# A twelve-stage decoder on eight cores: latent stage reordered, two weight packs loaded later, raw-query products moved ahead of the recurrence

## The chip, the cores and the metric

The kernel runs on the 8 cores of one Trainium2 chip, each core on its own sequence of 128 rows by 128 columns. Each core has TensorE (matrix products into PSUM), VectorE, ScalarE, GpSimd and SyncE (which issues most DMAs here). The cores share no data. The metric is the device time in us of the slowest core.

## The reference

Twelve residual steps, each on the layer norm of the running `x`:

```python
x = x + _L0_attn_ref(_layernorm(x), ...)      # latent attention with rotary tables (stage L0a)
x = x + _L0_xattn_ref(_layernorm(x), ctx, ctx, ...)
x = x + _L0_ffn_ref(...)                      # hinge network
x = x + _L1_attn_ref(...)                     # phase memory
x = x + _L1_xattn_ref(..., ctx, ...)
x = x + _L1_ffn_ref(...)                      # ternary weights, 8-bit activations
x = x + _L2_attn_ref(...)                     # recurrence, 128 steps of tanh(x_t + h @ Wh.T)
x = x + _L2_xattn_ref(..., ctx, ...)
x = x + _L2_ffn_ref(...)                      # 8 experts, top 2
x = x + _L3_attn_ref(...)                     # windowed attention
x = x + _L3_xattn_ref(..., ctx, ctx, ...)
x = x + _L3_ffn_ref(...)
```

In the latent attention the values go through two small matrices in a row, so the kernel multiplies these first (`mixed`, `joined`) and adds a constant `value_bias`, made of two biases and the same matrices, through the output product.

## The kernel before, in words

One core holds its whole 128 by 128 `x` as one tile (`residual`). Every stage is a Python function that appends one program per engine; the engines run these programs in the order in which they are written, and wait for each other by counting semaphores: `pe_done`, `act_done`, `vec_done`, `pool_done`. There is no loop on the chip and no scheduler: what stands first in the code of an engine runs first. The order of TensorE's products is thus set by hand.

Weights lie in packs, one DMA each. SyncE issues x, C, context, R, L0, V0, rows, X0, L1, X1, L2, L3, M2 in this order at the very start; ScalarE issues Q and U. L3 (2433 KB) and M2 (2248 KB) are the largest.

Where TensorE has to wait it is given products of zeros, the fillers (`fill`, line 229, 128 by 512 columns; `fill_columns`, line 235, 320 columns), whose numbers stand in the table `FILLS`. Their results are never read.

The latent stage (`latent_stage`, stage L0a): layer norm, query and key products (lines 710, 711), `mixed` (713), the turned context (716), four rotary products each of 4 row parts (699), `joined` (727), the values (731), the map (736), masks (386, 390), scores (749, 405), the shift by the lowest score (416), sums and weighing (423, 429), then `bias` (761 and 763, eight products of one column), the residual (766), a bias row (768), the value bias (770), the keys of the next stage (543) and the output (773). VectorE multiplies the rotary products with tables in four rows (639), and ends with `resultT` (486). The next layer norm begins with line 199.

The recurrence (`recurrence`, stage L2a) follows the ternary network, whose new residual VectorE writes in line 1324. A step is 4 products (1450) on TensorE, a tanh on ScalarE (1430), and two fillers (235) behind the products; at some steps another product stands in the place of the fillers: `raw_query_step` places there what the query of the next attention needs (`centred`, `residualT` and others).

The experts (`experts_ffn`, stage L2f) put a bias into a bank of PSUM (1668) before each expert's product (1684); six banks serve eight experts, so the biases of the last two wait until VectorE has read the first two results.

Of the kernel before, what the change touches and what calls it, by code (L numbers as in the profile page):

```python
# [18 lines left out]
ALU = mybir.AluOpType  # L19
# [8 lines left out]
LAT = 32  # L28
# [20 lines left out]
    "U": [("lat_k", 128), ("l2o", LAT), ("wv", D), ("v_b", 1)],  # L49
# [9 lines left out]
    "L2": [("wi", D), ("wh", D), ("ih_b", D), ("xq", D), ("xk", D), ("xo", D)],  # L59
    "M2": [("wg", EXPERTS), ("experts", EXPERTS * 2 * EH), ("wo", 2 * D), ("bo", D), ("priority", EXPERTS)],  # L60
    "L3": [("sq", D), ("sk", D), ("sv", D), ("so", D), ("sparse", T), ("centre", D)] + CROSS +
# [8 lines left out]
FILLS = dict(rstd=1, scaled=1, start=9, norm=7, lines=3, mask=3, q=2, score0=0, score1=0, score2=0, turn0=0, turn1=0,  # L70
# [24 lines left out]
def build(nc, packs, rows_dram, x_dram, ctx_dram, out_dram, order):  # L95
    with ExitStack() as stack:
# [507 lines left out]
        def latent_stage():  # L604
# [11 lines left out]
            k_bank, context_bank, mixed_bank = psum[:, 7, 0:128], psum[:, 4, 0:128], psum[:, 5, 0:LAT]  # L616
            joined_banks, value_bank, map_bank = psum[:, ROUNDS:2 * ROUNDS, 256:256 + LAT], psum[:, 4, 384:512], bank(0)
            bias_bank = psum[:, 5, 0:1]
# [29 lines left out]
            def scalar(act):  # L648
# [9 lines left out]
                act.wait_ge(pe_done, P.after(f"{s}.q"))  # L658
                act.activation(qk[0], q_bank, ACT.Identity, bias=W("Q", "q_b")).then_inc(act_done, A.step(f"{s}.q"))
                act.wait_ge(pe_done, P.after(f"{s}.mixed"))  # L660
                act.copy(mixed, mixed_bank).then_inc(act_done, A.step(f"{s}.mixed"))
                act.wait_ge(pe_done, P.after("contextT"))
                act.copy(contextT[:], context_bank).then_inc(act_done, A.step("contextT"))
                act.wait_ge(pe_done, P.after(f"{s}.joined"))
                act.copy(joined.rearrange("p (g c) -> p g c", g=ROUNDS), joined_banks).then_inc(
                    act_done, A.step(f"{s}.joined"))
                act.wait_ge(pe_done, P.after(f"{s}.v"))
# [10 lines left out]
                act.wait_ge(pe_done, P.after(f"{s}.bias"))  # L678
                act.activation(value_bias, bias_bank, ACT.Identity, bias=W("Q", "l2o_b")).then_inc(
                    act_done, A.step(f"{s}.value_bias"))  # L680
# [22 lines left out]
            def tensor(pe):  # L703
# [3 lines left out]
                ln_tensor(pe, s, 0)  # L707
                pe.wait_ge(loaded["Q"], 16)
                pe.wait_ge(vec_done, V.after(f"{s}.xnT"))
                pe.matmul(q_bank, W("Q", "wq"), normedT, start=True, stop=True).then_inc(pe_done, P.step(f"{s}.q"))  # L710
                pe.matmul(k_bank, W("Q", "wk"), normedT, start=True, stop=True).then_inc(pe_done, P.step(f"{s}.k"))
                pe.wait_ge(loaded["U"], 16)
                pe.matmul(mixed_bank, W("U", "lat_k"), W("U", "l2o"), start=True, stop=True).then_inc(
                    pe_done, P.step(f"{s}.mixed"))
                pe.wait_ge(loaded["ctx"], 16)
                pe.transpose(context_bank, context[:], ident).then_inc(pe_done, P.step("contextT"))
                pe.wait_ge(loaded["R"], 16)
# [3 lines left out]
                pe.wait_ge(vec_done, V.after(f"{s}.k"))  # L721
# [3 lines left out]
                for g in range(ROUNDS):  # L725
                    part = slice(LAT * g, LAT * g + LAT)
                    last = pe.matmul(joined_banks[:, g], W("U", "wv", part=part), mixed[part], start=True, stop=True,
                                     skip_group_check=True)
                last.then_inc(pe_done, P.step(f"{s}.joined"))
                pe.wait_ge(act_done, A.after(f"{s}.joined"))  # L730
# [28 lines left out]
                for g in range(ROUNDS):  # L759
                    part = slice(LAT * g, LAT * g + LAT)  # L760
# [133 lines left out]

        def raw_query_step(pe, s, t, states):

            if t == 72:
                pe.matmul(bank(0, 128), W("L3", "centre"), W("L2", "xq"), start=True, stop=True).then_inc(
                    pe_done, P.step(f"{s}.centred"))
            elif t == 80:  # L900
# [1066 lines left out]
```

## Time and profile before

| | |
|---|---|
| Median of 3 runs | 214.59 us (213.16, 214.59, 216.05) |
| The profiled execution | 215.98 us |
| Its span, core 7 (slowest) | 214.2 us |
| Spans of the 8 cores | 211.4 to 214.2 us |
| TensorE busy | 196.3 us (92%), 2498 products |
| VectorE, ScalarE, GpSimd busy | 99.3, 83.5, 28.2 us |
| DMA | 9.00 MB in 2191 packets, nearly all in the first 33 us |

The profile shows one execution. Times of events count from the start of the core's span. The busy time of TensorE includes the fillers. The granted clock (PEclk) is the share of TensorE's full clock that the throttle lets through. A row of the timeline reads: start, length, engine, line, operation, tiles, shape, count, and in brackets the idle time of the engine ahead of it and what ended it.

### The profile page before, as it was taken

Reading aid. Unit: us, or ns where it says so; the run is one execution under the profiler, and the core shown is the slowest. Engines: PE = TensorE matmul, PEld = TensorE weight load, DVE = VectorE, ACT = ScalarE, POOL = GpSimd, SP = SyncE. Lnnn points to the kernel's source line nnn. Section 1 sums busy time; section 2 is a strip of 40 time slices with the busy share of each in tenths; the row PEclk is TensorE's granted clock in tenths of the full one; section 3 lists DMA queues with packets and bytes.
Section 4 is the critical chain, followed back from the end, with each engine's and each line's share of the span. In section 5 each row is a group of like instructions: output and inputs, shape, how many; then the busy total and the mean of one; then the engine's idle time right before and its main releaser. Section 6 shows DMA issues by size and latency. Waiting matters only on the chain.

```text
span 214.2 us, 5757 instructions; the slowest of 8 cores (211.4 to 214.2 us)
## 1 busy us (share of the span) xinstructions
PE 196.3 (92%) x2498; PEld 103.8 (48%) x2498; DVE 99.3 (46%) x282; ACT 83.5 (39%) x295; POOL 28.2 (13%) x69
## 2 busy tenths in 40 slices
PE   8897999999989789999999999999999998998983
PEld 2746737677448333333334333334474373853531
DVE  2365115455662760810521999100524964437564
ACT  4224334598115563333232333333455441418230
POOL 5001106609610000100000100000210000200000
PEclk9999669999999999999999999999999999999999
DMA  4999960000000000000000000000000000000000
GB/s 116 269 316 333 340 235 3 3 0 3 0 0 3 0 0 3 3 3 0 3 3 3 2 5 3 3 0 3 5 3 0 0 0 3 0 3 0 0 0 14
DMA packets 2191, 9.00 MB, mean 42 GB/s; under 512 B 243, under 2 KB 1267, under 8 KB 1779
## 3 DMA queue, kind: packets, MB, share of 16 engines
q1 hardware_dynamic: 1878, 8.36, 12.3%
q8 instruction: 19, 0.31, 0.6%
q10 hardware_dynamic: 288, 0.28, 0.4%
q14 instruction: 6, 0.05, 0.1%
HBM read 8.58 MB, written 0.07 MB: 40 GB/s over the span
## 4 chain that ended last, share of the span: by engine, by line
PE 79%; DVE 11%; issue 4%; ACT 3%; POOL 2%; DVEq 0%; POOLq 0%
PE psum L235 16%; PE psum L1450 14%; PE psum L229 9%; PE psum L416 5%; PE psum L1684 3%; PE psum L423 3%; PE psum L396 2%; PE psum L429 2%; PE psum L264 1%; DVE lowest L471 1%; PE psum L241 1%; PE psum L1694 1%; PE psum L249 1%; PE psum L390 1%; PE psum L1668 1%
## 5 line engine op out<-in xcount | busy, mean ns | idle before, releaser
L235 PE MATMUL psum<-zeros 128*32 128x320 bf16 x244 | 52.7, 297 | 0.0
L1430 ACT ACTIVATE scratch<-psum 128x1 f32<-128x1 f32 x128 | 21.9, 171 | 48.4 <-PE psum L1450 47.8
L1450 PEld LDWEIGHTS psum<-scratch,weights_L 128*32 128x32 f32 x1016 | 20.0, 108 | 42.5 <-ACT scratch L1430 41.5
L229 PE MATMUL psum<-zeros 128*128 128x512 bf16 x133 | 36.9, 410 | 1.0 <-DVE zeros L621 1.0
L1450 PE MATMUL psum<-scratch,weights_L 128*32 128x1 f32 x1016 | 30.8, 181 | 2.0
L229 PEld LDWEIGHTS psum<-zeros 128*128 128x128 bf16 x133 | 13.2, 105 | 15.8 <-issue 4.9
L447 ACT ACTIVATE probs<-psum 128x512 f32<-128x512 f32 x20 | 11.0, 598 | 21.2 <-PE psum L416 21.2
L185 ACT ACT_TABLE_LOAD x12 | 15.4, 1283 | 1.8 <-PEq L1963 1.6
L471 DVE TENSOR_REDUCE lowest<-psum 128x4 f32<-128x512 f32 x20 | 12.5, 683 | 5.8 <-PE psum L396 4.1
L235 PEld LDWEIGHTS psum<-zeros 128*32 128x32 bf16 x244 | 15.1, 96 | 0.0
L416 PE MATMUL psum<-minus,lowest 128*128 128x128 bf16 x160 | 11.0, 220 | 1.4 <-POOL lowest L461 1.4
L573 POOL TENSOR_TENSOR key_blocks_L<-keysT_L,weights_C 128x512 f32<-128x512 f32 x4 | 4.2, 1039 | 53.0 <-DVE keysT_L L560 29.6
L416 PEld LDWEIGHTS psum<-minus,lowest 128*128 128x128 bf16 x160 | 9.0, 98 | 3.4 <-POOL lowest L461 2.3
L459 POOL CAST lowest<-lowest 128x4 bf16<-128x4 f32 x15 | 2.8, 188 | 51.5 <-DVE lowest L471 50.3
L423 PE MATMUL psum<-probs,sum_blocks 128*32 128x128 f32 x160 | 8.6, 276 | 1.1 <-issue 1.1
L216 ACT ACTIVATE log_var<-moments,ln_eps 128x1 f32<-128x1 f32 x11 | 3.2, 294 | 15.8 <-DVE moments L201 15.4
L1684 PE MATMUL psum<-weights_M,normedT_padded 128*128 128x512 f32 x16 | 7.6, 611 | 0.0
L340 ACT ACTIVATE probs<-psum,lowest 128x128 f32<-128x128 f32 x16 | 5.6, 379 | 3.4 <-DVE lowest L354 3.4
L486 DVE TENSOR_TENSOR resultT<-psum,inversesT 128x128 f32<-128x128 f32 x4 | 1.2, 292 | 12.3 <-ACT inversesT L481 12.3
L199 DVE BATCH_NORM_STATS2 stats<-psum 128x6 f32<-128x128 f32 x9 | 2.7, 299 | 8.5 <-PE psum L773 2.9
L923 DVE COPY raw_qT<-psum 128x120 f32<-128x120 f32 x1 | 0.3, 281 | 13.1 <-PE psum L910 13.1
L205 DVE TENSOR_SCALAR normed<-psum,moments,rstd 128x128 f32<-128x128 f32 x9 | 3.7, 410 | 4.6 <-ACT rstd L218 4.6
(412 smaller groups left out, 296.9 us busy)
## 6 DMA issues: line engine op xcount, KB each, us to landing
weights_L<-in_L SPq DMA_DIRECT2D x1, 2433.0 KB, 20.1
weights_M<-in_M SPq DMA_DIRECT2D x1, 2248.0 KB, 25.8
weights_X<-in_X SPq DMA_DIRECT2D x1, 1089.0 KB, 12.1
weights_L<-in_L SPq DMA_DIRECT2D x1, 613.0 KB, 8.5
weights_X<-in_X SPq DMA_DIRECT2D x1, 463.0 KB, 7.3
weights_L<-in_L SPq DMA_DIRECT2D x1, 384.0 KB, 13.1
weights_R<-in_R SPq DMA_DIRECT2D x1, 256.0 KB, 5.2
weights_L<-in_L SPq DMA_DIRECT2D x1, 192.0 KB, 5.4
```

What stands on the lines that cost most here:

```text
L185: act.preload_act_table_set(name)
L229: pe.matmul(target, zeros16[:], over_slots(zeros16[:])[:, 0:target.shape[-1] // T], start=True, stop=True)
L235: pe.matmul(psum[32 * j:32 * j + 32, n, 0:5 * 64], zeros16[:, 0:32], zeros16[:, 0:64].unsqueeze(1).broadcast_to([128, 5, 64]), start=True, ...
L340: last = act.activation(probs[:, g, j], score_bank(g, j), ACT.Exp, bias=lowest[:, h:h + 1], scale=-1.0, accum_out=sums[:, h:h + 1])
L396: pe.matmul(bank(g), query[part], keys[part].rearrange("p j k -> p (j k)"), start=not filled, stop=True, skip_group_check=True).then_inc(p ...
L416: last = pe.matmul(scores_of(g)[:, j], lowest16[:, part, h:h + 1].broadcast_to([128, T]), minus16[:], start=False, stop=part == 1, skip_gr ...
L423: last = pe.matmul(psum[LAT * j:LAT * j + LAT, 2, 0:128], sum_blocks[:, LAT * g:LAT * g + LAT], probs[:, g, j], start=first, stop=g == ROU ...
L447: act.activation(probs[:, g].rearrange("p j k -> p (j k)"), bank(TURNED[g]), ACT.Exp, scale=-1.0).then_inc(act_done, A.step(f"{s}.exp{g}"))
L471: vec.tensor_reduce(lowest[:, SLOTS * g:SLOTS * g + SLOTS], slots(bank(g)), AXIS_X, ALU.min).then_inc(vec_done, V.step(f"{s}.lowest{g}"))
L1430: act.activation(states[:, t:t + 1], bank(2)[:, t:t + 1], ACT.Tanh).then_inc(state_made, 1)
L1450: last = pe.matmul(psum[32 * j:32 * j + 32, 2, t:t + 1], W("L2", "wh", 32 * j, 32), states[:, t - 1:t], start=False, stop=True, skip_group ...
L1684: pe.matmul(hidden_bank(e), normedT, W("M2", "experts", e * 2 * EH, 2 * EH), start=False, stop=True).then_inc(pe_done, P.step(f"{s}.hidden ...
```

## The change

1. In the latent stage `mixed` stands first, with a filler behind it; `joined` and the value bias stand right behind query and key, ahead of the rotary products. The eight one-column products become one product with 128 columns of stationary weights (pack U holds `l2o` four times side by side for it) and four small ones. Two fillers of 256 columns stand ahead of the value product. ScalarE's copies follow the new order.
2. SyncE waits for the transposed layer norm of the third stage (`L0f.xnT`) before it issues L3 and M2. The matrix `centre` moves from L3 to L2.
3. The residual, `residualT` and `centred` products leave steps 72, 80 and 116 of the recurrence and stand ahead of its layer norm, where three fillers stay of seven; VectorE takes two of them over right after the transposed norm.
4. In the experts all eight biases get a bank of their own: that of the seventh stands ahead of the gating logits, that of the eighth ahead of the sixth expert's product.

```diff
-    "U": [("lat_k", 128), ("l2o", LAT), ("wv", D), ("v_b", 1)],
+    "U": [("lat_k", 128), ("l2o", ROUNDS * LAT), ("wv", D), ("v_b", 1)],
...
-FILLS = dict(rstd=1, scaled=1, start=9, norm=7, lines=3, mask=3, q=2, score0=0, score1=0, score2=0, turn0=0, turn1=0,
+FILLS = dict(turned=1, ropes=2, recurrence=3, rstd=1, scaled=1, start=9, norm=7, lines=3, mask=3, q=2, score0=0, score1=0, score2=0, turn0=0, turn1=0,
...
+                pe.matmul(bias_bank, W("U", "l2o"), W("Q", "k_lat_b"), start=True, stop=False, skip_group_check=True)
+                for g in range(ROUNDS):
+                    part = slice(LAT * g, LAT * g + LAT)
+                    pe.matmul(bias_bank[part], mixed[part], W("U", "v_b", part=part), start=False, stop=True,
+                              skip_group_check=True)
...
-                for g in range(ROUNDS):
-                    part = slice(LAT * g, LAT * g + LAT)
-                    pe.matmul(bias_bank[part], W("U", "l2o"), W("Q", "k_lat_b"), start=True, stop=False,
-                              skip_group_check=True)
-                    last = pe.matmul(bias_bank[part], mixed[part], W("U", "v_b", part=part), start=False, stop=True,
-                                     skip_group_check=True)
-                last.then_inc(pe_done, P.step(f"{s}.bias"))
...
+        def raw_query_products(pe, s, n):
+
+            pe.wait_ge(vec_done, V.after("L1f.out"))
+            pe.matmul(out_bank(n), ident, residual[:], start=True, stop=False)
+            pe.matmul(bank(5, 128), residual[:], ident, start=True, stop=True)
+            pe.matmul(bank(4, 128), W("L2", "centre"), W("L2", "xq"), start=True, stop=True).then_inc(
+                pe_done, P.step(f"{s}.centred"))
...
-                ln_tensor(pe, s)
+                raw_query_products(pe, "L2x", n)
+                ln_tensor(pe, s, FILLS["recurrence"])
...
-            joined_bank = [bank(6, 128), bank(3, 128)]
+            joined_bank = [bank(0, 128), bank(1, 128)]
...
-            hidden_bank = lambda e: bank((0, 1, 2, 3, 4, 5)[e % 6])
+            hidden_bank = lambda e: bank((0, 1, 2, 3, 4, 5, 7, 6)[e])
...
                 bias(5)
+                pe.wait_ge(act_done, A.after(f"{s}.residual"))
+                bias(6)
...
-                    if e >= 6:
-                        pe.wait_ge(vec_done, V.after(f"{s}.gated{e - 6}"))
-                        bias(e)
+                    if e == 5:
+                        pe.wait_ge(vec_done, V.after(f"{s}.less"))
+                        bias(7)
...
-                for p in ("X0", "L1", "X1", "L2", "L3", "M2"):
+                for p in ("X0", "L1", "X1", "L2"):
+                    sync.dma_start(weights[p][:], packs[p]).then_inc(loaded[p], 16)
+                sync.wait_ge(vec_done, V.after("L0f.xnT"))
+                for p in ("L3", "M2"):
                     sync.dma_start(weights[p][:], packs[p]).then_inc(loaded[p], 16)
```

The front of the latent stage on TensorE, before, from the transposed layer norm to the values:

```order
L241 MATMUL psum<-weights_C,normed 128x128
L710 MATMUL psum<-normedT_padded,weights_Q 128x128
L711 MATMUL psum<-normedT_padded,weights_Q 128x128
L713 MATMUL psum<-weights_U 128x32
L716 MATMUL psum<-weights_C,context 128x128
L699 MATMUL psum<-scratch,weights_R 128x128 x16
L727 MATMUL psum<-scratch,weights_U 128x32 x4
L731 MATMUL psum<-scratch,normedT_padded 128x128
```

The same place of the changed kernel (line 707 is `mixed`, 712 and 714 query and key, 718 `joined`, 720 and 723 the value bias, 726 the context, 697 the rotary products, 736 the values):

```order
L241 MATMUL psum<-weights_C,normed 128x128
L707 MATMUL psum<-weights_U 128x32
L229 MATMUL psum<-zeros 128x512
L712 MATMUL psum<-normedT_padded,weights_Q 128x128
L714 MATMUL psum<-normedT_padded,weights_Q 128x128
L718 MATMUL psum<-scratch,weights_U 128x32 x4
L720 MATMUL psum<-weights_Q,weights_U 128x1
L723 MATMUL psum<-weights_U,scratch 32x1 x4
L726 MATMUL psum<-weights_C,context 128x128
L697 MATMUL psum<-scratch,weights_R 128x128 x16
L229 MATMUL psum<-zeros 128x256 x2
L736 MATMUL psum<-scratch,normedT_padded 128x128
```

`joined` and the value bias moved from behind the rotary products and from the tail to ahead of the rotary products, and three fillers came in.

The tail of the latent stage on TensorE, before, from the last weighing products to the output (lines 761 and 763 stand four times in turn):

```order
L429 MATMUL psum<-probs,values_self 32x128 x4
L761 MATMUL psum<-weights_Q,weights_U 32x1
L763 MATMUL psum<-weights_U,scratch 32x1
...
L766 MATMUL psum<-residual,weights_C 128x128
L768 MATMUL psum<-rows,ones 128x128
L770 MATMUL psum<-weights_V,small 128x128
L543 MATMUL psum<-contextT,weights_X 128x128
L773 MATMUL psum<-weights_V,resultT 128x128
```

The same place of the changed kernel:

```order
L429 MATMUL psum<-probs,values_self 32x128 x4
L764 MATMUL psum<-residual,weights_C 128x128
L766 MATMUL psum<-rows,ones 128x128
L768 MATMUL psum<-weights_V,small 128x128
L543 MATMUL psum<-contextT,weights_X 128x128
L771 MATMUL psum<-weights_V,resultT 128x128
```

The eight one-column products are gone from between the weighing and the residual product.

The head of the recurrence on TensorE, before, from the last product of the ternary network to the input products:

```order
L1375 MATMUL psum<-ternary_L,scratch 128x128 x4
L229 MATMUL psum<-zeros 128x512 x7
L241 MATMUL psum<-weights_C,normed 128x128
L229 MATMUL psum<-zeros 128x512
L1443 MATMUL psum<-normedT_padded,weights_L 128x128
```

The same place of the changed kernel:

```order
L1374 MATMUL psum<-ternary_L,scratch 128x128 x4
L908 MATMUL psum<-residual,weights_C 128x128
L909 MATMUL psum<-weights_C,residual 128x128
L910 MATMUL psum<-weights_L 128x128
L229 MATMUL psum<-zeros 128x512 x3
L241 MATMUL psum<-weights_C,normed 128x128
L229 MATMUL psum<-zeros 128x512
L1444 MATMUL psum<-normedT_padded,weights_L 128x128
```

Three products (residual, `residualT`, `centred`) came in from the steps, and four of seven fillers left.

## Rows read from the trace of the kernel before

**Rows 1.** The cores: span and mean granted TensorE clock.

```profile
core 0: 213.8 us, clock 0.976
core 1: 211.5 us, clock 0.984
...
core 4: 212.8 us, clock 0.997
...
core 7: 214.2 us, clock 0.984
```

**Rows 2.** The chain of waits of core 7, by engine.

```profile
PE 79%; DVE 11%; issue 4%; ACT 3%; POOL 2%; DVEq 0%; POOLq 0%
```

**Rows 3.** Start of second and third layer norm: core 1, core 0, core 7.

```profile
24.97 0.30 DVE L199 BATCH_NORM_STATS2 stats<-psum 128x6 f32<-128x128 f32 x1 [1.94 <-PE psum L773]
36.73 0.30 DVE L199 BATCH_NORM_STATS2 stats<-psum 128x6 f32<-128x128 f32 x1 [0.58 <-PE psum L886]
25.57 0.30 DVE L199 BATCH_NORM_STATS2 stats<-psum 128x6 f32<-128x128 f32 x1 [1.94 <-PE psum L773]
38.96 0.30 DVE L199 BATCH_NORM_STATS2 stats<-psum 128x6 f32<-128x128 f32 x1 [0.58 <-PE psum L886]
25.57 0.30 DVE L199 BATCH_NORM_STATS2 stats<-psum 128x6 f32<-128x128 f32 x1 [2.92 <-PE psum L773]
39.42 0.30 DVE L199 BATCH_NORM_STATS2 stats<-psum 128x6 f32<-128x128 f32 x1 [0.58 <-PE psum L886]
```

**Rows 4.** Core 7: stretch, length, busy us (count) by engine, granted clock, DMA share, GB/s.

```profile
20.00:22.00 2.00, 0.94 (x21) 0.63 (x19) 0.00 (x0) 0.34 (x2) 0.00 (x0) 1.00 1.00 331
22.00:26.00 4.00, 4.00 (x25) 3.34 (x24) 0.69 (x3) 0.88 (x3) 0.34 (x1) 0.66 1.01 338
26.00:30.00 4.00, 3.99 (x10) 1.50 (x10) 0.49 (x2) 2.16 (x8) 0.69 (x1) 0.50 0.88 296
```

**Rows 5.** The same view of core 1.

```profile
8.00:15.00 7.00, 6.62 (x52) 3.48 (x53) 3.51 (x5) 1.42 (x4) 0.00 (x0) 0.54 0.96 293
26.00:30.00 4.00, 3.56 (x35) 1.87 (x37) 1.26 (x4) 1.72 (x7) 0.30 (x1) 1.00 0.94 319
```

**Rows 6.** Timeline of core 7, end of the latent stage.

```profile
21.17 0.31 PE L423 MATMUL psum<-probs,sum_blocks 128*32 128x128 f32 x3 [1.06 <-issue]
...
21.43 0.20 PE L761 MATMUL psum<-weights_Q,weights_U 128*32 128x1 f32 x2
...
22.35 0.29 DVE L486 TENSOR_TENSOR resultT<-psum,inversesT 128x128 f32<-128x128 f32 x1 [2.93 <-ACT inversesT L481]
...
22.78 0.49 PE L766 MATMUL psum<-residual,weights_C 128*128 128x128 f32 x2
```

**Rows 7.** Timeline of core 1, the residual product there.

```profile
23.17 0.49 PE L766 MATMUL psum<-residual,weights_C 128*128 128x128 f32 x2
```

**Rows 8.** Timeline of core 7, second pair of VectorE's rotary rows.

```profile
11.06 1.41 DVE L639 SCALAR_TENSOR_TENSOR scratch<-psum,weights_Q,weights_L 128x512 f32<-128x512 f32 x2 [0.84 <-ACT values_self L669]
```

**Rows 9.** DMA issues of core 7: KB, us from issue to landing; pack L3.

```profile
weights_L<-in_L SPq DMA_DIRECT2D x1, 2433.0 KB, 20.1
```

**Rows 10.** Timeline of core 7, head of the recurrence.

```profile
77.55 1.67 PE L229 MATMUL psum<-zeros 128*128 128x512 bf16 x7
...
77.75 0.35 DVE L1324 SCALAR_TENSOR_TENSOR residual<-psum,small,residual 128x128 f32<-128x128 f32 x1 [0.38 <-PE psum L1375]
...
79.65 0.33 PE L241 MATMUL psum<-weights_C,normed 128*128 128x128 f32 x1 [0.42 <-DVE normed L205]
```

**Rows 11.** Timeline of core 7: tanh ahead of step 72, and behind it.

```profile
121.41 0.17 ACT L1430 ACTIVATE scratch<-psum 128x1 f32<-128x1 f32 x1 [0.36 <-PE psum L1450]
...
122.00 0.17 ACT L1430 ACTIVATE scratch<-psum 128x1 f32<-128x1 f32 x1 [0.42 <-PE psum L1450]
```

**Rows 12.** Timeline of core 7, experts: a bias product and the next expert's.

```profile
169.51 0.39 PE L1668 MATMUL psum<-scratch,ones 3*128 3x512 bf16 x1
...
169.82 1.13 PE L1684 MATMUL psum<-weights_M,normedT_padded 128*128 128x512 f32 x2
```

More of the change, by code:

```diff
@@ L707, in tensor @@
                 ln_tensor(pe, s, 0)
+                pe.wait_ge(loaded["U"], 16)
+                pe.matmul(mixed_bank, W("U", "lat_k"), W("U", "l2o", 0, LAT), start=True, stop=True).then_inc(
+                    pe_done, P.step(f"{s}.mixed"))
+                fill(pe, bank(4), FILLS["turned"])
                 pe.wait_ge(loaded["Q"], 16)
                 pe.wait_ge(vec_done, V.after(f"{s}.xnT"))
-                pe.matmul(q_bank, W("Q", "wq"), normedT, start=True, stop=True).then_inc(pe_done, P.step(f"{s}.q"))
+                pe.matmul(first_q_bank, W("Q", "wq"), normedT, start=True, stop=True).then_inc(
+                    pe_done, P.step(f"{s}.q"))
                 pe.matmul(k_bank, W("Q", "wk"), normedT, start=True, stop=True).then_inc(pe_done, P.step(f"{s}.k"))
-                pe.wait_ge(loaded["U"], 16)
-                pe.matmul(mixed_bank, W("U", "lat_k"), W("U", "l2o"), start=True, stop=True).then_inc(
-                    pe_done, P.step(f"{s}.mixed"))
+                pe.wait_ge(act_done, A.after(f"{s}.mixed"))
+                for g in range(ROUNDS):
+                    part = slice(LAT * g, LAT * g + LAT)
+                    pe.matmul(joined_banks[:, g], W("U", "wv", part=part), mixed[part], start=True, stop=True,
+                              skip_group_check=True)
+                pe.matmul(bias_bank, W("U", "l2o"), W("Q", "k_lat_b"), start=True, stop=False, skip_group_check=True)
+                for g in range(ROUNDS):
+                    part = slice(LAT * g, LAT * g + LAT)
+                    pe.matmul(bias_bank[part], mixed[part], W("U", "v_b", part=part), start=False, stop=True,
+                              skip_group_check=True)
                 pe.wait_ge(loaded["ctx"], 16)
                 pe.transpose(context_bank, context[:], ident).then_inc(pe_done, P.step("contextT"))
+                pe.wait_ge(vec_done, V.after(f"{s}.k"))
                 pe.wait_ge(loaded["R"], 16)
@@ L724, in tensor @@
                 rope(pe, "k_swap")
-                for g in range(ROUNDS):
-                    part = slice(LAT * g, LAT * g + LAT)
-                    last = pe.matmul(joined_banks[:, g], W("U", "wv", part=part), mixed[part], start=True, stop=True,
-                                     skip_group_check=True)
-                last.then_inc(pe_done, P.step(f"{s}.joined"))
-                pe.wait_ge(act_done, A.after(f"{s}.joined"))
+                fill(pe, bank(6)[:, 256:512], FILLS["ropes"])
                 pe.matmul(value_bank, normedT, joined, start=True, stop=True, skip_group_check=True).then_inc(
@@ L895, in raw_query_step @@
         def raw_query_step(pe, s, t, states):
[L897 to L900, printed above, removed]
-                pe.wait_ge(vec_done, V.after("L3.weight_scales"))
-                pe.matmul(bank(3, 128), residual[:], ident, start=True, stop=True).then_inc(
-                    pe_done, P.step(f"{s}.residualT"))
-            elif t == 112:
-                pe.wait_ge(vec_done, V.after(f"{s}.residualT"))
+            if t == 112:
+                pe.wait_ge(vec_done, V.after("means.mean_values"))
                 pe.matmul(raw_bank, centred[:], residualT[:], start=True, stop=False, skip_group_check=True)
-            elif t == 116:
-                pe.matmul(out_bank(stage_of["L2a"]), ident, residual[:], start=True, stop=False)
             elif t == RAW_AT:
```

42 lines of the change are left out of this document (19 added, 23 removed).

## The prediction

> **What bounds the kernel now.** I read the span and granted clock of every core first, since the slowest core is the time. The profiled execution took 215.98 us, its slowest core 7 spans 214.2 us [rows 1], so 1.8 us lie around the span. That execution stands 1.39 us above the median of the runs shown (214.59), and 2.82 above the lowest (213.16). The reader should see two things in the list of cores: they do not end together (core 1 at 211.5, core 7 at 214.2), and a higher mean clock does not go with an earlier end (core 4 at 0.997 ends at 212.8).
>
> Second, the chain of waits of core 7: 79% of its span is TensorE [rows 2], so what leaves TensorE's queue in a stage where it ends last is worth its own duration, unless something else ends right behind it.
>
> Third, the start of the second and third layer norm (the L199 row of each stage) on three cores. From the second to the third, core 1 needs 36.73 - 24.97 = 11.76 us, core 0 needs 38.96 - 25.57 = 13.39, core 7 needs 39.42 - 25.57 = 13.85 [rows 3]. So the cores spread in the first 40 us, and I look there for the cause. The busy time by stretch names it: core 7 runs at a granted clock of 0.66 from 22 to 26 us and at 0.50 (1.2 of 2.4 GHz) from 26 to 30 [rows 4]; core 1 has 1.00 in the latter stretch and had its low clock earlier, 0.54 from 8 to 15 us, inside the latent stage [rows 5]. What TensorE of core 7 did before its clock fell: it was busy 0.94 of the 2.00 us from 20 to 22 [rows 4], because it stood 1.06 us inside the weighing products with nothing in the profile to wait for, and then went through the value-bias products, each with one column, from 21.43 to 22.78 [rows 6].
>
> **The change, part by part.**
>
> The value bias leaves the tail of the latent stage. Before, eight products stand between the weighing products and the residual product. On core 7 the first starts at 21.43, among the last weighing products, and the residual product at 22.78: 1.35 us, of which the first 0.1 overlaps weighing [rows 6], so I take 1.25. Does something else end right behind? The result that the last product of the stage waits for is ready at 22.35 + 0.29 = 22.64 [rows 6]. Without the bias the four products from residual to key product start at 21.53; on core 1, at full clock, residual to the next layer norm takes 24.97 - 23.17 = 1.80 [rows 3, 7], and a stage's last product with its way to VectorE shows as 0.58 of idle ahead of a layer norm [rows 3]. So the last product would be reached at 21.53 + 1.80 - 0.58 = 22.75, just after the result. TensorE stays last, and the whole 1.25 goes. Bounds: 1.35, and 1.0 if the result ends last by a little.
>
> The same work is added at the front of the stage: one wide product, four small ones, the joined products and a filler ahead of the rotary products, in TensorE's wait for pack R; pack U grows by 96 columns ahead of R. VectorE now idles 0.84 us before its second pair of rotary rows for the ScalarE copy of the values [rows 8]; that copy comes earlier with the joined products, but two new fillers and the copies of joined, value bias and context now stand ahead of it. Gain at most 0.84, loss at most the same small products laid open (1.25). The cover is the wait for R; where R is there early, they lie open. I take 0 and keep -0.4 to +0.4 for the range, as the loss needs R early and the gain needs it late.
>
> The low clock after the tail. If TensorE is no longer nearly idle from 20 to 23 us, its clock need not fall there. What that fall costs core 7 is 13.85 - 11.76 = 2.09 in the second stage [rows 3], and in the tail 25.57 - 22.78 = 2.79 against 1.80 on core 1, 0.99 [rows 3, 6, 7]: 3.08 together. Core 0 pays 13.39 - 11.76 = 1.63. I take it that both disappear, since the one-column products are replaced at once by full ones. Lower end: nothing disappears.
>
> The 1.06 us stand itself: the row shows only that no wait of the program explains it, while the DMA share is 1.00 [rows 4, 6]; late instructions would look like that. Pack L3 (2433 KB, 20.1 us from issue to landing [rows 9]) and M2 leave the queue until the third stage, but the packs ahead of them still fill it at that time. I count 0; upper end of the gain 1.06. The Trainium skill (Runtime: NRT & Kernel Launch, Instruction fetch mechanics) says that instructions come in 16 KiB blocks over a DMA queue of the sequencer's own and that crossing a block is mostly hidden; by that page the stand would be no fetch and there would be nothing to gain or lose here. The trace has 1.06 us standing inside one run of equal products, and the measurement decides that something is not hidden.
>
> Later loading costs nothing if nobody waits: both packs need about 15 us at the 331 GB/s of [rows 4] (4.7 MB), starting near 37 us, and the first reader of L3 comes in the recurrence, after 79.65 [rows 10]. Only the output DMA stands behind the new wait on SyncE's queue.
>
> The recurrence. Three of five special products leave the steps and a filler takes their place. A normal step has ScalarE idle 0.36 before its tanh, a step with such a product 0.42 [rows 11]: 3 x 0.06 = 0.18 gained. Ahead of the recurrence three products and three fillers replace seven fillers, and they wait for the new residual: 77.75 + 0.35 = 78.10 [rows 10]. The seven took 1.67, 0.24 each; six such from 78.10 end at 79.54, before the transpose starts at 79.65: cost 0. Were each product as long as the 0.49 of the residual product's row [rows 6], the end would be 78.10 + 1.47 + 0.72 = 80.29, a loss of 0.64. I take 0, the fillers' row being the nearer in kind: nothing waits between the six. VectorE's two extra copies follow the transposed copy and have the first eight steps as cover.
>
> The experts. A bias product between expert products costs 169.82 - 169.51 = 0.31 [rows 12]. Of the two that stand there one moves ahead of the gating logits. If it hides there, 0.31 is gained; if it delays the logits and with them VectorE's routing, up to 0.31 is lost. I take -0.15, as TensorE runs these products without a pause.
>
> **The sum.** On core 7: 214.2 - 1.25 - 3.08 - 0.18 - 0.15 = 209.5; core 0: 213.8 - 1.25 - 1.63 - 0.33 = 210.6; core 1: 211.5 - 1.58 = 209.9; core 4, which has no late fall to lose: 212.8 - 1.58 = 211.2. So core 4 would be the slowest: 211.2 + 1.8 = 213.0 for an execution like the profiled one. An execution like the lowest run (213.16; 1.8 less is 211.4, the end of core 1) has no late fall and gains only 1.58: 211.6. The median lies between the two; I predict **212.3 us**, 2.3 below the median before.
>
> **The rivals.**
> *The late fall stays.* If the stand of 1.06 us alone is what drops the clock, cores 7 and 0 keep their low stretch, and only the path terms go: 214.59 - 1.58 = 213.0. For it: the stand is not removed by anything I can point at. Against: the one-column products took more time than the stand.
> *The clock falls at the head of the recurrence: slower than before.* Four of seven fillers go, and TensorE now stands from the end of the down product until 78.10. In the row of core 7 the clock fell after a stretch where TensorE was half idle; if the thinner stretch before the recurrence does the same on the slowest core, the nearest price is the late fall's 3.08, and 212.3 + 3.1 = 215.4, 0.8 above the median before. It decides only if the slowest core falls; a core like 1 or 7 has 1.3 us or more to spare against core 4. The Trainium skill (TensorE: Matmul & The Clock Gate, Part 1) says that the throttled state is the default and that activity releases it, which speaks against dropping fillers; [rows 4] agrees in direction, with 0.94 of 2.00 busy before the fall.
> *The packs collide with stages three and four.* A stand of 1.06 us once or twice there: 213.4 to 214.4. Against: TensorE issues far fewer instructions per us in those stages than in the weighing.
> *The bias was not on the path.* If the result ends last, only the other terms go, about 214.2. Against: 22.64 for the result, against the last product long after 22.78.
>
> **How the numbers follow.** Chances: forecast 0.60, late fall stays 0.20, recurrence falls 0.10, collision 0.07, bias not on the path 0.03. The forecast's own spread is the 211.6 to 213.0 above with 0.6 either way for front, experts and recurrence. The range 211.0 to 214.2 holds all cases but the recurrence's fall and the edges. Two per cent, about what a measurement of this kernel can tell from no change, is 4.3 us: below 210.3 (all cores near 209.5 and the front gains too) 0.04; above 218.9 (falls in several stages at once) 0.03; within, 0.93.
>
> **What would show it.** Right: no one-column product after the weighing; the second layer norm of every core 1.25 us earlier; a granted clock of 1.00 from 22 to 30 us on all cores; 11.76 us between second and third layer norm everywhere; steps of the three left-out products with 0.36 idle; the expert run shorter by one bias. Wrong: clocks below 1.00 after 22 us, or near 80 us; the rotary rows of VectorE starting later than now; stands of TensorE between 37 and 52 us, while the packs load.

## The result and the profile after

The changed kernel takes 211.44 us (median of 4 runs, 210.63 to 212.03); the kernel before, run beside it, takes 215.32 (213.16 to 216.45). The ratio is 0.989, with a 95% interval of 0.985 to 0.994: faster, by 0.6 to 1.5%, so by less than 2%. Executions more than 1.5% above the fastest of their kernel, or with one half of the chip slower than the other, count in the medians, but not in the ratios and the mean spans, and one profile below (e5) is of such an execution. The prediction of 212.3 is 0.9 above the measured time, and its range holds it, but two of its terms were wrong and the slowest core is another than it named.

The list of cores, after, beside [rows 1]:

```profile
core 0: 207.6 us, clock 1.000
core 1: 210.0 us, clock 1.000
...
core 4: 207.9 us, clock 1.000
...
core 7: 207.4 us, clock 0.997
```

Seven cores end between 207.3 and 207.9; core 1 ends 2.1 later and sets the time (211.83 for this execution, so again 1.8 around the span). In two of the three other executions one core ends at 208.5 or 209.2 with a mean clock of 0.992, as a core whose clock fell does below (e4, e10); of these there is no trace, so falls have become rarer and may not be gone. The chain of waits of core 1 is nearly what that of core 7 was [rows 2]:

```profile
PE 79%; DVE 10%; issue 3%; ACT 3%; DMA 2%; POOL 2%; SPq 0%; DVEq 0%; POOLq 0%
```

Start of second and third layer norm, after, core 1 and then core 7 [rows 3]:

```profile
23.95 0.30 DVE L199 BATCH_NORM_STATS2 stats<-psum 128x6 f32<-128x128 f32 x1 [0.87 <-PE psum L771]
35.71 0.30 DVE L199 BATCH_NORM_STATS2 stats<-psum 128x6 f32<-128x128 f32 x1 [0.58 <-PE psum L884]
21.29 0.30 DVE L199 BATCH_NORM_STATS2 stats<-psum 128x6 f32<-128x128 f32 x1 [0.87 <-PE psum L771]
33.04 0.30 DVE L199 BATCH_NORM_STATS2 stats<-psum 128x6 f32<-128x128 f32 x1 [0.58 <-PE psum L884]
```

Both need 11.75 to 11.76 for the second stage; core 7 needed 13.85. But core 7 also reaches the second norm 4.28 earlier than before (25.57), where the terms on its path foretold 2.24 (1.25 for the bias, 0.99 of the low clock); 1.06 more is the stand, which is gone, and the last 0.98 is about what the front gives: the values' product starts at 9.29 instead of 10.16, as the rotary products take 1.47 instead of 2.09. The stretches of core 7, after, beside [rows 4]; columns as there:

```profile
8.00:15.00 7.00, 6.57 (x112) 3.94 (x104) 4.40 (x7) 1.50 (x6) 0.14 (x1) 1.00 0.94 309
20.00:22.00 2.00, 2.00 (x13) 1.57 (x14) 0.77 (x3) 0.55 (x3) 0.42 (x1) 1.00 0.00 0
22.00:26.00 4.00, 3.56 (x24) 1.71 (x26) 1.05 (x3) 2.00 (x8) 0.62 (x1) 1.00 0.00 0
26.00:30.00 4.00, 3.63 (x81) 2.97 (x76) 2.86 (x6) 1.96 (x4) 2.55 (x10) 1.00 0.00 0
```

The granted clock stays at 1.00 from 8 to 30 us, TensorE is busy all of 20 to 22 (0.94 of 2.00 before), and the DMA share there is 0 where it was 1.00. From 8 to 15 us, five cores had 0.54 to 0.56 before ([rows 5] is one of them); after, none is below 1.00.

The tail of the latent stage on core 7, after [rows 6]:

```profile
19.48 0.49 PE L764 MATMUL psum<-residual,weights_C 128*128 128x128 f32 x2
...
20.12 0.29 DVE L486 TENSOR_TENSOR resultT<-psum,inversesT 128x128 f32<-128x128 f32 x1 [1.49 <-ACT inversesT L481]
...
20.86 0.39 PE L771 MATMUL psum<-weights_V,resultT 128*128 128x128 f32 x2
```

The residual product follows the weighing; the result is ready at 20.41, the last product waits only for TensorE and starts at 20.86, and residual to norm takes 21.29 - 19.48 = 1.81, the 1.80 of core 1 before.

The slowest core, core 1, is slow at the front. Its TensorE, after, then the values' product on core 7:

```profile
5.59 0.47 PE L241 MATMUL psum<-weights_C,normed 128*128 128x128 f32 x1 [0.59 <-DMA weights_C<-in_C]
...
9.37 2.09 PE L697 MATMUL psum<-scratch,weights_R 32*128 32x128 f32 x32
...
11.79 0.63 PE L736 MATMUL psum<-scratch,normedT_padded 128*128 128x128 f32 x2
...
9.29 0.39 PE L736 MATMUL psum<-scratch,normedT_padded 128*128 128x128 f32 x2
```

It stands 0.59 us before pack C, and its products then run at the durations of half clock: 0.63 for the values against 0.39, 2.09 for the rotary products against 1.47 on core 7, until some 13 us. The reader should note that the clock column shows 1.00 for core 1 from 6 to 13 us all the same: no fall is recorded there, and the durations say that the clock had not risen yet. Only the durations tell. The stand before pack C is not enough for this: core 2 stands longer, and its products take 0.39 all the same, since its clock had risen within the nine fillers at the start (3.40 us for them, 4.02 on core 1). Core 2:

```profile
5.24 0.33 PE L241 MATMUL psum<-weights_C,normed 128*128 128x128 f32 x1 [0.86 <-DMA weights_C<-in_C]
```

Late loading, after, core 1 [rows 9]; L3 lands at 49 us, M2 at 55:

```profile
weights_L<-in_L SPq DMA_DIRECT2D x1, 2369.0 KB, 10.8
weights_M<-in_M SPq DMA_DIRECT2D x1, 2248.0 KB, 16.6
```

The second pair of rotary rows starts without idle time on core 7 (0.84 before) [rows 8]; then, both on core 1, the head of the recurrence [rows 10] and a tanh that used to follow a special product [rows 11]:

```profile
10.08 1.41 DVE L639 SCALAR_TENSOR_TENSOR scratch<-psum,weights_Q,weights_L 128x512 f32<-128x512 f32 x2
```

```profile
74.53 0.46 PE L908 MATMUL psum<-residual,weights_C 128*128 128x128 f32 x2 [0.54 <-DVE residual L1323]
...
75.92 0.33 PE L241 MATMUL psum<-weights_C,normed 128*128 128x128 f32 x1
...
118.17 0.17 ACT L1430 ACTIVATE scratch<-psum 128x1 f32<-128x1 f32 x1 [0.36 <-PE psum L1451]
```

### The profile page after: what moved, and what is told of

Its sections match the earlier page's. It is cut to its first block, busy times and chain, and to the rows that moved or that the text cites. A ratio compares the mean times of both kernels' runs of the same rounds, so it can differ in the third digit from the quotient of the medians.

```text
span 210.0 us, 5756 instructions; the slowest of 8 cores (207.3 to 210.0 us)
## 1 busy us (share of the span) xinstructions
PE 193.5 (92%) x2497; PEld 102.3 (49%) x2497; DVE 99.3 (47%) x282; ACT 83.4 (40%) x295; POOL 28.2 (13%) x69
## 4 chain that ended last, share of the span: by engine, by line
PE 79%; DVE 10%; issue 3%; ACT 3%; DMA 2%; POOL 2%; SPq 0%; DVEq 0%; POOLq 0%
PE psum L235 16%; PE psum L1451 14%; PE psum L229 7%; PE psum L416 5%; PE psum L1688 3%; PE psum L423 2%; PE psum L396 2%; DMA weights_C<-in_C 2%; PE psum L429 2%; PE psum L264 1%; DVE lowest L471 1%; PE psum L1698 1%; PE psum L241 1%; PE psum L249 1%; PE psum L1670 1%
## 5 line engine op out<-in xcount | busy, mean ns | idle before, releaser
L235 PE MATMUL psum<-zeros 128*32 128x320 bf16 x250 | 54.0, 297 | 0.0
L229 PE MATMUL psum<-zeros 128*128 128x512 bf16 x132 | 35.8, 399 | 1.0 <-DVE zeros L621 1.0
```

The source lines that it names most:

```text
L229: pe.matmul(target, zeros16[:], over_slots(zeros16[:])[:, 0:target.shape[-1] // T], start=True, stop=True)
L235: pe.matmul(psum[32 * j:32 * j + 32, n, 0:5 * 64], zeros16[:, 0:32], zeros16[:, 0:64].unsqueeze(1).broadcast_to([128, 5, 64]), start=True, ...
```

## The experiments

In what follows a core falls when its granted clock drops to about half, early (at the front) or late (in the tail); it rises late when its clock is still low behind the fillers at the start. The stand is idle time of TensorE in the weighing that the profile puts down to no wait.

The theory after the result: the clock has two places to fall, TensorE's wait for pack R (low from 8 to 15 us) and the one-column products of the tail (low from 22 to 30 us), and the change closes both. In the kernel before, six cores run at full clock when they come to the wait for R: the five that wait 1.00 to 1.50 us fall, core 2 with 0.49 does not. Core 5, whose rotary products then take 2.09 instead of 1.47:

```profile
7.85 2.09 PE L699 MATMUL psum<-scratch,weights_R 32*128 32x128 f32 x32 [1.50 <-DMA weights_R<-in_R]
```

The rival: the later loading did it, by taking away the stand in the weighing.

The time is that of the slowest of eight cores, and cores fall by chance, so I read two more things beside it: the mean span of all cores over the runs, and the clock by core. The mean span was 207.9 for the changed kernel, and for the kernel before, in the four groups of runs (e1 to e4, e5 to e8, e9 to e11, e12), 210.8, 211.4, 210.9 and 210.8. The changed kernel was not timed beside e1 to e12, so a difference from its 207.9 that is no larger than the 0.6 between these groups is weak evidence.

| kernel | median us | ratio to before (95%) | mean span |
|---|---|---|---|
| e1_loads_early | 211.57 | 0.984 (0.980 to 0.987) | 208.5 |
| e2_loads_late_alone | 213.24 | 0.990 (0.986 to 0.995) | 209.7 |
| e3_no_fillers | 211.90 | 0.985 (0.981 to 0.989) | 208.9 |
| e4_bias_in_tail | 212.46 | 0.986 (0.982 to 0.989) | 209.0 |
| e5_filled_wait | 216.19 | 0.997 (0.992 to 1.003) | 210.7 |
| e6_filled_and_late | 212.32 | 0.986 (0.981 to 0.991) | 209.2 |
| e7_start11 | 210.39 | 0.978 (0.974 to 0.982) | 207.9 |
| e8_c_first | 215.19 | 1.000 (0.997 to 1.003) | 212.3 |
| e9_turned_only | 211.70 | 0.983 (0.978 to 0.989) | 208.0 |
| e10_start11_turned_only | 210.88 | 0.980 (0.975 to 0.986) | 208.0 |
| e11_c_and_u | 212.16 | 0.987 (0.981 to 0.992) | 208.3 |
| e12_eight_at_front | 212.51 | 0.990 (0.983 to 0.996) | 209.3 |

**e1_loads_early**

```diff
-                for p in ("X0", "L1", "X1", "L2"):
-                sync.wait_ge(vec_done, V.after("L0f.xnT"))
-                for p in ("L3", "M2"):
+                for p in ("X0", "L1", "X1", "L2", "L3", "M2"):
```

> The changed kernel, but packs L3 and M2 are issued at the start, as in the kernel before; all the rest is changed. Theory (the reordered latent stage alone keeps the clock up, the later loading is worth nothing): median 211.4 within 0.7, second layer norm at 21.3 to 21.7 us on a core whose clock rose by 6.5 us, granted clock 1.00 from there to the end of the kernel, no stand of TensorE above 0.5 us in the weighing. Rival (the later loading took away the stand of 1.06 us, and with it the late fall): the stand of about 1.1 us is back in the weighing on some cores, median 212.4 to 214.5, some core below clock 1.00 between 22 and 30 us.

The time agrees with the theory, the trace with half of the rival. The stand is back on two cores, core 5 (below) and core 6 (0.71):

```profile
20.69 0.27 PE L423 MATMUL psum<-probs,sum_blocks 128*32 128x128 f32 x1 [1.32 <-issue]
...
22.00:26.00 4.00, 3.78 (x22) 2.29 (x20) 1.37 (x5) 2.01 (x9) 1.04 (x1) 1.00 0.97 339
```

Core 5 is the slowest of its execution, but its clock does not fall there: without one-column products a stand of 1.32 us alone did not drop it. The mean span is 208.5 - 207.9 = 0.6 longer without the later loading, no more than the groups differ; in the time nothing of it is seen.

**e2_loads_late_alone**: the kernel before with the opposite of that diff.

> The kernel before with one edit: SyncE waits for the transposed norm of the third stage before it issues L3 and M2. Theory (latent stage alone did it): no change, 214.6 within 1.2, half-clock stretches stay in the latent stage or in the second stage of every core. Rival (later loading did it): the stand of 1.06 to 1.22 us in the weighing is gone on every core, no core falls between 22 and 30 us, median 211.5 to 213.5.

No core stands above 0.3 us in the weighing, so the stand belongs to the early loads. Between the two theories the time lies in the middle: mean span 1.1 below before (0.7 over all twelve executions), which my theory had put at nothing. Five of the eight cores fall at the front as before, and of the other three one still falls in the tail, without a stand ahead of it. That is core 6, 20 to 22 and 22 to 26 us:

```profile
20.00:22.00 2.00, 2.00 (x15) 1.65 (x14) 0.09 (x1) 0.57 (x2) 0.00 (x0) 1.00 0.00 0
22.00:26.00 4.00, 3.62 (x12) 1.34 (x11) 1.09 (x4) 2.21 (x9) 1.04 (x1) 0.59 0.00 0
```

**e3_no_fillers**

```diff
-FILLS = dict(turned=1, ropes=2, recurrence=3, ...
+FILLS = dict(turned=0, ropes=0, recurrence=3, ...
```

> The changed kernel without its three new fillers in the latent stage (one behind mixed, two ahead of the values); order and loads stay changed. Theory (the fillers keep TensorE occupied where the clock used to fall): half-clock stretches between 7 and 15 us come back on several cores, and these pass the second layer norm some 2 to 3.7 us later than 21.4; median 212.5 to 214.5. Rival (the moved products fill the wait for pack R, the fillers are idle weight): no fall, second layer norm at 21.1 to 21.5, median 210.8 to 211.6.

The theory's mechanism holds, though the time moved less than expected: cores 3, 4, 5 and 7 fall again. Start of the second norm on core 3, on core 6 (which keeps its clock), and the stretch from 8 to 15 us of the two:

```profile
23.84 0.30 DVE L199 BATCH_NORM_STATS2 stats<-psum 128x6 f32<-128x128 f32 x1 [0.87 <-PE psum L771]
21.15 0.30 DVE L199 BATCH_NORM_STATS2 stats<-psum 128x6 f32<-128x128 f32 x1 [0.87 <-PE psum L771]
```

```profile
8.00:15.00 7.00, 6.88 (x46) 3.45 (x46) 3.51 (x5) 1.74 (x6) 0.00 (x0) 0.55 0.96 293
8.00:15.00 7.00, 6.31 (x105) 3.70 (x98) 4.54 (x7) 1.35 (x5) 0.19 (x2) 1.00 0.99 299
```

An early fall costs such a core 23.84 - 21.15 = 2.7; cores 5 and 7, whose clock is 0.76 in this stretch, lose less (22.25 and 22.36). Mean span is 1.0 longer than with the fillers, the slowest core hardly later: a core that fell is about as late as the core that rose late.

**e4_bias_in_tail**: the changed kernel with the eight products of one column back behind the weighing, and the copy of `value_bias` behind the inverses, as in the diff of the change.

> The changed kernel with the value bias put back as eight one-column products behind the weighing, and its ScalarE copy behind the inverses; joined, fillers, loads, recurrence and experts stay changed. Theory (the one-column products lie on the path, and drop the clock on some cores): second layer norm 1.25 us later on every core, and on some cores a half-clock stretch between 22 and 30 us that costs 2 to 3 us more; median 212.7 to 215.5. Rival (on the path only, no fall without the stand): every core 1.25 later, clock 1.00, median 212.4 to 213.0. Second rival (the bias hides, or its move cost as much at the front as it gave in the tail): 211.0 to 212.0.

The theory, at its low end: mean span 1.0 longer. Cores whose clock stays up pass the second norm at 21.91 to 22.34, some 0.6 to 0.9 later and not 1.25: the front gets 0.5 back, as the wide and the four small products (7.09 to 7.57 on core 0) are gone from it. Three of eight cores fall in the tail, none with a stand, and though TensorE counts as busy from 20 to 26 us. Core 5:

```profile
22.00:26.00 4.00, 4.00 (x16) 1.84 (x14) 0.89 (x3) 2.53 (x9) 1.04 (x1) 0.62 0.00 0
```

Its second stage takes 35.74 - 22.44 = 13.30 instead of 11.71. So e1 has the stand and no fall, e4 the products and falls: the products drop the clock, on some cores and not on others.

**e5_filled_wait**

```diff
+                fill(pe, bank(0), 3)
                 pe.wait_ge(loaded["R"], 16)
```

> The kernel before with one edit: three fillers of 512 columns stand in TensorE's wait for pack R. Theory (the early fall comes from this wait): the half-clock stretches between 7 and 15 us disappear on nearly all cores, mean span of the cores 0.8 to 1.8 us below that of the kernel before (210.8 by now), while the late falls between 22 and 30 us stay or become more frequent, so that the slowest core and the time hardly move: median 213.5 to 215.5. Rival (the fall has another cause, such as the products of four row parts that follow): early falls stay as frequent, mean span unchanged or 0.2 to 0.6 longer.

As the theory had it, no core is below 1.00 from 8 to 15 us, and the time does not move. The mean span is 0.8 shorter over the 5 of 12 executions that count, but 0.3 longer over all 12, so a gain of it is not shown. Every one of the eight cores now stands in the weighing, for 0.92 to 2.49 us, core 5 longest:

```profile
21.41 0.66 PE L423 MATMUL psum<-probs,sum_blocks 128*32 128x128 f32 x8 [2.49 <-issue]
```

and seven then fall in the tail. In the kernel before, the two cores that stood (2 and 7) were among those that had no early fall [rows 6]. A core that keeps its clock at the front comes to the place of the stand earlier: here at 18.4 to 20.8 us, in the kernel before at 21.5 to 22.8 on the six cores that did not stand or only for 0.17. What it stands for is told further down, under the stand.

**e6_filled_and_late**: the kernel before with the diffs of e5 and e2 together.

> The kernel before with two edits: three fillers in the wait for pack R, and packs L3 and M2 loaded from the third stage on. No work is moved or reshaped. Theory (falls and stand are two separate losses, and add up): early falls gone, stand gone, some short late falls from the one-column products left; mean span 209.0 to 209.6, median 212.3 to 213.2. Rival (the order of the front matters by itself, ScalarE's copies included): mean span 209.6 to 210.2, not better than the later loading alone (209.7).

The theory, in time and mean: 211.4 - 209.2 = 2.2 of mean span, where the two edits alone gave 0.8 and 1.1 (ratios 0.986, 0.997 and 0.990). That is little more than their sum, so that one edit adds to the other's gain is seen in the traces, where the fill alone brings eight stands and both together none, and not in the times. In ratio these few lines give as much as the whole change (0.986 and 0.989). The last 1.3 of mean span (209.2 to 207.9) would be the moved bias (up to 1.25 less 0.5, and the falls it still causes: core 4 here), the recurrence and the experts (0.33); no run separates these.

**e7_start11**: `start=9` becomes `start=11` in the changed kernel.

> The changed kernel with 11 fillers instead of 9 at the start. Theory (what is left of the spread is a core whose clock rises only near 13 us, after TensorE stood 0.6 to 0.9 us before pack C): the late rise disappears, the slowest core falls from 209.6 to 208.0 to 208.6, at 0.2 to 0.5 us more on each core; median 209.9 to 210.6. Rival (the longer start lies on the path, the late rise comes from elsewhere): every core 0.4 to 0.9 us later, median 211.6 to 212.4.

The theory, and the fastest kernel of this study: 210.39 (209.98 to 210.98), ratio 0.978. The changed kernel has 0.989 against its own runs of before; the two were not timed side by side, and their ranges overlap by 0.35 us. The earliest and the latest core:

```profile
core 3: 207.2 us, clock 0.995
...
core 5: 208.5 us, clock 0.999
```

The mean span is that of the changed kernel (207.9); only the spread shrank: the slowest core of a run ends at 208.7 on the mean instead of 209.6, and no core of the profile reaches its second norm after 22.4. In the six executions the only cores to end after 208.5 are three with a mean clock of 0.992, so that falls are left and late rises are not.

**e8_c_first**

```diff
+                act.dma_start(weights["C"][:], packs["C"]).then_inc(loaded["C"], 16)
                 act.dma_start(weights["Q"][:], packs["Q"]).then_inc(loaded["Q"], 16)
...
-                sync.dma_start(weights["C"][:], packs["C"]).then_inc(loaded["C"], 16)
```

> The changed kernel with pack C issued by ScalarE ahead of Q and U, instead of by SyncE behind x. Theory (TensorE stands before C, and the stand makes the late rise): C lands near 3.5 to 4 us, TensorE goes on at 4.7 to 5.0 without a stand, second layer norm 0.2 to 0.6 us earlier on the cores that waited for C, late rises rarer; median 210.0 to 211.0. Rival (Q and U arrive later by as much and take its place as the wait): no change, 211.2 to 211.9.

The rival, far beyond its price. C lands at 2.9 to 3.8 us, but U, now third on ScalarE's queue, lands at 7.3 to 8.4 instead of 4.9 to 5.7, and `mixed`, the first product of the new order, waits for it; core 7:

```profile
8.39 0.63 PE L708 MATMUL psum<-weights_U 128*128 128x32 f32 x2 [3.63 <-DMA weights_U<-in_U]
```

After this stand seven of eight cores fall. All of the gain is gone: the new order stands on U being early.

**e9_turned_only** (`ropes=0`) and **e10_start11_turned_only** (`start=11` as well):

> The changed kernel without the two fillers ahead of the values; the filler behind mixed stays. Theory (the clock is held by what stands in the wait for the transposed norm and pack R, the two later fillers are on TensorE's path for nothing): no fall between 7 and 15 us, second layer norm 0.1 to 0.25 us earlier than in the changed kernel on a core at full clock, mean span 207.7 to 207.9, median 211.1 to 211.5. Rival (these two hold the clock): falls on about half of the cores as without all three fillers, mean span 208.6 to 209.0, median 211.7 to 212.1.

> The changed kernel with 11 fillers at the start and without the two ahead of the values. Theory (the two edits are independent): no fall, no late rise, mean span 207.7 to 207.9, median 210.1 to 210.4. Rival (without the two, falls return): mean span 208.4 to 209.0, median 211.0 to 212.0.

In e9 neither the theory nor the rival is met fully: mean span 208.0, one core falls (core 0, 0.53 from 8 to 15 us, where R landed at 8.0 and TensorE stood 0.48, no longer than core 2 of the kernel before, which kept its clock), the others pass the second norm at 21.2 to 21.7 against 21.3 to 21.7. The two fillers ahead of the values neither cost nor give what these runs can tell. With 11 at the start no core falls at the front, but 210.88 is not below the 210.39 of e7; one core falls at 158 us, in the experts, for reasons that stay open.

**e11_c_and_u**: as e8, but U issued by SyncE behind x.

> The changed kernel with pack C issued by ScalarE ahead of Q, and pack U by SyncE behind x; each of the two queues has one of the two late packs in second place. Theory (pack C ahead of Q lost only because U fell to third place and mixed, which stands first, waited for it): U lands near 5 us, no wait of 2.6 to 3.6 us, C by 3.8 us, TensorE goes on at 4.7 to 5.0; median 210.2 to 211.4, second layer norm at 21.0 to 21.5 us. Rival (what costs is C itself ahead of Q, or the context and R behind it): median 212 to 215.

Between the two: the wait of 3.63 on core 7 is down to 0.37 (0.57 at most, on core 2), C lands by 3.6, but now Q lands at 5.2 to 6.3 instead of 3.2 to 3.9, the second norm comes at 21.1 to 22.5 on seven cores, one of which falls, and at 23.8 on one that rises late. Mean span 208.3, 0.4 over the changed kernel, within what groups differ by. What one pack gains, the next loses.

**e12_eight_at_front**

```diff
-                pe.matmul(bias_bank, W("U", "l2o"), W("Q", "k_lat_b"), start=True, stop=False, skip_group_check=True)
                 for g in range(ROUNDS):
                     part = slice(LAT * g, LAT * g + LAT)
+                    pe.matmul(bias_bank[part], W("U", "l2o", 0, LAT), W("Q", "k_lat_b"), start=True, stop=False,
+                              skip_group_check=True)
```

> The changed kernel with the value bias at its new place ahead of the rotary products, but again as eight products instead of one wide and four small ones. Theory (at the front TensorE, not pack R, ends last, so whatever stands there lies on the path): second layer norm 0.5 to 0.8 us later on each core, mean span 208.4 to 208.8, median 211.9 to 212.6. Rival (the wait for pack R covers the front): no change, mean span 207.8 to 208.1, median 211.2 to 211.7. Second rival (eight poor products at the front drop the clock as in the tail): falls between 7 and 15 us on some cores, median 212.5 to 214.

The second rival on top of the theory. On core 3, which keeps its clock, the eight products fill 7.38 to 8.58, 1.20 against 0.48 for the five, and the rotary products start later by this difference of 0.72, and by 0.47 that comes from ahead (8.84 against 7.65 on core 3 of the changed kernel):

```profile
7.38 0.22 PE L722 MATMUL psum<-weights_Q,weights_U 128*32 128x1 f32 x2
...
8.58 0.33 PE L727 MATMUL psum<-weights_C,context 128*128 128x128 f32 x1
...
8.84 1.47 PE L697 MATMUL psum<-scratch,weights_R 32*128 32x128 f32 x32
```

Six of eight cores fall among or behind them; core 0, from 8 to 15 us:

```profile
8.00:15.00 7.00, 7.00 (x55) 4.04 (x54) 3.51 (x5) 1.74 (x6) 0.00 (x0) 0.52 0.95 299
```

Mean span is 1.4 longer, and the median that of e4, where the same eight products stand in the tail (212.51 and 212.46). Moved as they were, they would have given nothing that these runs can tell; it is the wide form that lets them stand there.

## Why the prediction was right or wrong, point by point

*The bias out of the tail, -1.25*: right at its place (1.81 from residual to norm, the result ready 0.45 ahead of the last product). But 0.5 of it is paid at the front.

*The late low clock*: right, none is left in the profile, and for the reason given, the one-column products: e4 brings falls back without the stand, e1 the stand without a fall. The rival of the fall that stays is out.

*The front, 0 (-0.4 to +0.4)*: wrong, and the step that failed. I asked only what lies open when R is early, "the cover is the wait for R", and so priced the wait's length. Its price is the clock: in the same wait five cores of the kernel before fell to 0.54 to 0.56 [rows 5], which I had before me and took for given. Fillers, `joined` and the wide product now stand in it, and no core falls. That is worth up to 2.7 to a core that fell (e3), on top of the -1.25: core 5, with an early and no late fall, reaches its second norm at 21.57 instead of 25.00, 3.4 earlier, as 1.25 - 0.5 + 2.7 would have it. That the wait is the cause is shown by e5, where fillers in it end the early falls with nothing else changed.

*The stand, 0 (up to 1.06)*: wrong. It goes with the early loads: before, e1 and e5 have stands of 0.7 to 2.5 us on 2, 2 and 8 cores, and none of the eleven traces with late loads has one above 0.24 (core 4 of the changed kernel). The traces also tell what TensorE stands for. Two DMA queues carry instructions; the larger one's line on the page of before:

```profile
q8 instruction: 19, 0.31, 0.6%
```

By the DMA records of the traces, one of this queue's packets (16384 bytes) lands on each core shortly before or in the weighing. Every stand lies at one and the same of its 64 products, the 52nd in the kernel before and the 39th in e1 and the changed kernel; three fillers more ahead of it move the place by three (e5: the 49th). And the twelve stands end 1.29 to 1.58 us after that packet has landed, while in before, after, e1, e2, e5 and e6 no core gets past this place sooner than 1.25 after it. The loads make the packet late: e5 and e6 differ in them alone, and it lands at 18.3 to 20.8 us in e5 and at 15.7 to 17.1 in e6. So TensorE seems to wait for its next instructions, as the prediction suspected, though the trace does not say which engine the packet is for; and L3 and M2 do hold the packet up, which the prediction had put at nothing. The Trainium skill (Runtime: NRT & Kernel Launch, Instruction fetch mechanics) says that the cost of crossing a block of instructions is mostly hidden; in these twelve stands it is not, with a DMA share near 1.00 at the time.

*Later loading costs nothing*: right, no reader waits. The rival of the collision is out too: from 36 to 60 us TensorE pauses for 0.45 us at most on any core, 0.39 before.

*Recurrence -0.18, head 0, experts -0.15*: right. The tanh behind the former special steps has 0.36 idle, and from the first tanh to the last it takes 69.51 us on the mean of the cores, 69.72 before; from the norm's start to the first tanh core 0 needs 3.17 (core 1 before: 3.16); from the experts' norm to the next 14.71 instead of 14.86, on core 1. The rival of a fall at the head of the recurrence did not come.

*The sum by core*: 209.5 to 211.2 foretold, with core 4 last because it had "no late fall to lose". Its lateness was a clock that rose late, at the front: its half-clock products last until 17 us (map 1.98, as on cores that fell). Measured are 207.3 to 207.9 on seven cores, 2 to 3 less, and 210.0 on core 1; the second norm comes 1.0 (core 1) to 4.5 (core 4) earlier, and not 1.25 on every core. The time came out only 0.9 below the forecast because the slowest of eight pays for one late rise: a wrong step hidden by a maximum, and in so far luck.

What is left open: why a core falls in the experts in e10, and what decides which cores rise late.

## What to carry to other kernels

A wait of TensorE is priced twice, by its length and by the clock that it may cost behind it; products of one column count as waiting for the second price (3 of 8 cores fell in e4, 6 of 8 in e12), so make them one wide product before moving them anywhere. Where several cores must all be lucky, read the mean over cores beside the slowest: it showed effects of 0.6 to 1.0 us that the time hid. And a core that is saved early reaches the next trouble earlier: the fill alone brought stands on all eight cores and left the time where it was (ratio 0.997), and with late loads the stands were gone (0.986).

## What the runs showed of the hardware

An unrecorded low clock reads as 1.00: core 1 of the changed kernel shows 1.00 while its values' product takes 0.63 instead of 0.39 us. Two fillers more at the start (some 0.45 us each at half clock) cost nothing on the mean span, 207.9 in both, and no late rise is seen in the six executions. TensorE seems to stand for its own instructions: twelve stands of 0.7 to 2.5 us end 1.29 to 1.58 us after a packet of instructions has landed. And the order of four packs at the start undoes the whole gain: U, third on its queue, lands 2.4 to 2.7 us later, and the median is 215.19 instead of 211.44, the ratio to before 1.000 instead of 0.989.
